# The experts' first 512 tokens beside the last fifteen units of a state-space scan

## What was changed

The experts' steps are reordered: first the 33 steps of the tokens 0 to 511, then the 33 of the others. From unit 17 on each unit of the scan shares a slot with 2, 2 and 1 steps in turn, so 25 steps lie beside units 17 to 31 and 41 follow. For that the second block, the third block's result for the first two sequences, and their choice of experts are all placed before unit 17. Every pair of experts is now loaded twice, and split twice. The rows of C are written to memory once and come back by DMA, each over all partitions (they were spread by TensorE and copied by ScalarE). The weights' high halves move from VectorE to ScalarE, the activations' low halves from GpSimd to VectorE, the copies of the second block's hidden activations from VectorE to GpSimd, and its weights' high halves too. VectorE's addition of two states in the first 12 units is dropped; TensorE sums both. The products of an activation stay in PSUM. At the start ctx is loaded in two parts, its first half and the convolution first.

```diff
+FIRST = 17
+SLOT_STEPS = (2, 2, 1)
+def steps_of(n):
+    def before(m):
+        units = min(m, UNITS) - FIRST
+        return units // 3 * 5 + (0, 2, 4)[units % 3] + max(0, m - UNITS)
+    return range(before(n), min(before(n + 1), STEPS)) if n >= FIRST else range(0)
+RING = (2, 3, 5, 6)            # PSUM banks for gate and up, in turn
 # SyncE
+            def load_C(n):
+                b, j = n // UPB, n % UPB
+                if n >= CRING:
+                    sp.wait_ge(g_Ch, 2 * (n - CRING + 1))
+                src = crow[NG * j:NG * (j + 1), b * L:(b + 1) * L].partition_broadcast(P)
+                sp.dma_start(Csb[:, n % CRING], src).then_inc(d_C[n % CRING], 16)
+            def load_experts(k):
+                if k >= 2:
+                    sp.wait_ge(g_gu, k - 1)
+                    sp.wait_ge(g_dp, k - 1)
+                sp.dma_start(raw[k % 2][:, :], experts_in[k % TURNS]).then_inc(d_raw[k % 2], 16)
...
+            for n in range(FIRST, SLOTS):
+                for k in steps_of(n):
+                    if k + 2 < STEPS:
+                        load_experts(k + 2)
+                    if k + 2 == TURNS:
+                        write_rows(1)
+                    if k + 2 < STEPS:
+                        load_rows(k + 2)
+                if n + 3 < UNITS:
+                    load_C(n + 3)
 # GpSimd
+            for n in range(FIRST, SLOTS):
+                for i, k in enumerate(steps_of(n)):
+                    if k + 1 < STEPS:
+                        gu_lo(k + 1)
+                        dp_lo(k + 1)
+                    if n < UNITS and i == 0:
+                        times_C(n, 0)
+                if n < UNITS:
+                    times_C(n, 1)
 # ScalarE
+            def gu_hi(k):
+                act.wait_ge(d_raw[k % 2], 16 * (k // 2 + 1))
+                if k >= 2:
+                    act.wait_ge(t_up2, k - 1)
+                nc.scalar.activation(flat(guhi[k % 2][:, :, :, :]), raw[k % 2][:, 0:4 * P], ACT.Copy).then_inc(a_gu, 1)
...
+            for n in range(FIRST, SLOTS):
+                for k in steps_of(n):
+                    act_silu(k)
+                    if k + 1 < STEPS:
+                        gu_hi(k + 1)
+                    act_hi(k)
+                    if k + 1 < STEPS:
+                        dp_hi(k + 1)
+                if n + 2 < UNITS:
+                    decay(n + 2)
...
 # VectorE
-            def add_pair(n):
-                dve.wait_ge(g_Ch, 2 * (n + 1) + CREDIT)
-                H0, H1 = (H[:, n % HRING, :, s] for s in range(2))
-                nc.vector.tensor_tensor(H0, H0, H1, ALU.add).then_inc(v_pair, 1)
...
+            for n in range(FIRST, SLOTS):
+                if n < UNITS:
+                    unit_dBu(n)
+                for i, k in enumerate(steps_of(n)):
+                    act_parts(k)
+                    if n < UNITS and i == 0:
+                        unit_scan(n, 0)
+                    act_lo(k)
+                if n < UNITS:
+                    unit_scan(n, 1)
...
 # TensorE
+            for n in range(FIRST, SLOTS):
+                if FIRST < n < UNITS - 1:
+                    spread(n + 1)
+                if n < UNITS + 2 and n > FIRST:
+                    sum_states(n - 2)
...
+                for k in steps_of(n):
+                    gate_up(k)
+                    if k == 1:
+                        to_expert_rows(0)
+                    if k >= 2:
+                        down(k - 2)
```

More of the change, by code:

```diff
@@ L60 @@
 NCOL = 48
[L63 to L74, removed]
+SCAN_B, SCAN_Y = 4, 7
@@ new lines @@
+L0_BANKS = (0, 1, 2, 3, 5, 6)
+RING = (2, 3, 5, 6)
+ACC = ((0, 1), (4, 7))
+FIRST = 17
+SLOT_STEPS = (2, 2, 1)
+TWO_LAST = UNITS
+def steps_of(n):
[3 more added lines that the diff above has]
+    return range(before(n), min(before(n + 1), STEPS)) if n >= FIRST else range(0)
+SLOTS = next(n for n in range(UNITS, UNITS + STEPS) if STEPS - 1 in steps_of(n)) + 1
+L0_USES = ([("xin", 0), ("xin", 1), ("qk", 0), ("xd", 0), ("qk", 1), ("dt", 0), ("dt", 1), ("qk", 2), ("qk", 3)]
+           + [("en", b) for b in range(B)] + [("xin", 2), ("xin", 3)] + [("xt", b) for b in range(B)]
+           + [("attT", b) for b in range(B)] + [("xm", b) for b in range(B)]
+           + [("xd", 1), ("dt", 2), ("dt", 3)] + [("x16", b) for b in range(B)]
+           + [("up", k) for k in range(FT)] + [("dn", 0), ("dn", 1)] + [("up", k) for k in range(FT, 2 * FT)]
+           + [("yT", 0), ("dn", 2), ("hT", 0), ("dn", 3), ("yT", 1), ("hT", 1)])
@@ L99, in build, with place_ring @@
+def place_ring():
+    last = {BANK[use]: use for use in L0_USES}
+    BANK.update({("lg", 0): ACC[0][0], ("WT", 0): ACC[0][1]})
+    BEFORE.update({("lg", 0): last[ACC[0][0]], ("WT", 0): last[ACC[0][1]]})
+    for i, use in enumerate(ring_uses()):
+        bank = RING[i % len(RING)]
+        BANK[use], BEFORE[use], last[bank] = bank, last[bank], use
+place_ring()
 def build(nc, x_in, ctx_in, wqk_in, cols_in, inproj_in, conv_in, xproj_in, dtproj_in, w0_in, w1_in, b1_in,
-          gate_in, experts_in, wrow, out):
+          gate_in, experts_in, wrow, crow, out):
@@ L134, in build @@
         H = sb("H", [P, HRING, 2, NG, L], F32)
-        Csb = sb("Csb", [P, 2, NG, L], F32)
-        zero = sb("zero", [P, P], F32R)
+        Csb = sb("Csb", [P, CRING, NG, L], F32)
+        raw = [sb(f"raw{i}", [P, 4 * P + D], F32) for i in range(2)]
+        xlow = sb("xlow", [ROWS, T], F32)
         l0 = ExitStack()
@@ L143, in build @@
         w1lo = sb("w1lo", [P, FT, D], F32R, l0)
+        one = ExitStack()
+        ctxT = sb("ctxT", [P, B, L + 3], F32, one)
+        winc = sb("winc", [P, 4, D], F32, one)
+        qT = sb("qT", [P, T], F32, one)
+        kT = sb("kT", [P, T], F32, one)
+        one.close()
+        hid = sb("hid", [P, FT, HALF], F32R, l0)
+        pad = sb("pad", [P, 16], F32, l0)
+        two = ExitStack()
+        att = sb("att", [P, B, 2, L], F32, two)
+        two.close()
+        XTr = sb("XTr", [P, 2, T], F32R, l0)
+        three_ = ExitStack()
+        attT = sb("attT", [P, B, 2, L], F32, three_)
+        three_.close()
+        XN16 = sb("XN16", [P, NT, D], F16, l0)
+        e16 = sb("e16", [P, NT, D], F16, l0)
+        four = ExitStack()
+        corr = sb("corr", [P, 2, HALF], F32, four)
+        four.close()
+        hid16 = sb("hid16", [P, 4, HALF], F16, l0)
         b1 = sb("b1", [P, D], F32, l0)
-        sel1 = sb("sel1", [XROWS, 2 * NS], F32, l0)
+        sel1 = sb("sel1", [XROWS, NS], F32, l0)
         negmx = sb("negmx", [P, B, 2], F32, l0)
@@ L271, in _, with store_C, load_rows @@
             sp.dma_start(gate[:, :, :], gate_in).then_inc(d_gate, 16)
[L273 to L288, removed]
+            def store_C(m):
+                sp.wait_ge(a_xlow, m + 1)
+                sp.dma_start(crow[:, tok(m)], xlow[R + NS:ROWS, tok(m)]).then_inc(d_crow, 16)
+                sp.wait_ge(d_crow, 16 * (m + 1))
+            def load_C(n):
[9 more added lines that the diff above has]
+                sp.dma_start(raw[k % 2][:, :], experts_in[k % TURNS]).then_inc(d_raw[k % 2], 16)
+            def load_rows(k):
+                e, rows = k % TURNS, tok(k // TURNS)
+                if k >= 3:
+                    sp.wait_ge(v_act2, k - 2)
+                for i in range(2):
+                    src = wrow[2 * e + i:2 * e + i + 1, rows].broadcast_to([NI, HALF])
+                    sp.dma_start(wb[k % 3][i * NI:(i + 1) * NI, :], src).then_inc(d_wb[k % 3], 16)
             def write_rows(hf):
@@ L386, in gu_lo, with hidden @@
+            def hidden(ks):
+                for k in ks:
+                    pool.wait_ge(a_gelu, k + 1)
+                    if k >= FT:
+                        pool.wait_ge(t_dn, 2)
+                    nc.gpsimd.tensor_copy(hid[:, k % FT], hid16[:, k % 4]).then_inc(g_hid, 1)
+            def gu_lo(k):
+                pool.wait_ge(a_gu, k + 1)
+                i = k % 2
                 nc.gpsimd.tensor_tensor(flat(gulo[i][:, :, :, :]), raw[i][:, 0:4 * P], plain(flat(guhi[i][:, :, :, :])),
@@ L426, in _, with dp_lo @@
-            for k in range(AHEAD):
-                single(k)
-            with pool.Fori(0, (TURNS - AHEAD) // 2) as q:
-                double(0, 2 * q + AHEAD, 4 * q + AHEAD)
-                double(1, 2 * q + (AHEAD + 1), 4 * q + (AHEAD + 2))
-            double(0, TURNS - 1, STEPS - AHEAD - 2)
-            for k in range(STEPS - AHEAD, STEPS):
-                single(k)
+            def dp_lo(k):
+                pool.wait_ge(a_dp, k + 1)
+                nc.gpsimd.tensor_tensor(dplo[k % 3][:, :], raw[k % 2][:, 4 * P:], plain(dphi[k % 3][:, :]),
+                                        ALU.subtract).then_inc(g_dp, 1)
@@ new lines, in _ @@
+            for n in range(FIRST):
+                for c in range(2):
+                    times_C(n, c)
+                hidden({5: range(0, 3), 6: range(3, 6), 7: range(6, 8), 9: range(8, 12), 11: range(12, 16)}.get(n, ()))
+                if n == 15:
+                    gu_lo(0)
```

(293 more changed lines are left out.)

786 lines of the change are left out of this document (226 added, 560 removed).

## What the kernel has to compute

```python
# block 3: scan (u, dt, B, C come from ctx; d_inner 256, 16 states)
def step(state, inp):
    d, b, c, u = inp
    dA = exp(d[..., None] * A)
    state = state * dA + (d * u)[..., None] * b[:, None, :]
    y = einsum('bdn,bn->bd', state, c)
    return state, y
y = (y + D * x) * silu(z)          # z is layernorm of the running x
# block 4: 64 experts of width 64, top 8 by logits, and one shared expert
logits = x @ gate_w.T              # x is layernorm of the running x
W = zeros.at[rows, topi].set(softmax(topv))
gate, up = split(einsum('nh,eih->nei', x, gu_w))
out = einsum('nei,ehi->nh', silu(gate) * up * W[:, :, None], dp_w)
out = out + sigmoid(x @ sh_gate1_w.T) * shared_expert(x)
```

## The kernel as it stood

| | before |
|---|---|
| median of 3 runs | 559.64 us (558.31 to 626.07) |
| span of the profiled execution | 556.4 us |
| TensorE matmuls busy | 460.4 us (83%), 1872 |
| VectorE busy | 370.8 us (67%) |
| ScalarE busy | 247.4 us (44%) |
| GpSimd busy | 297.3 us (53%) |
| mean granted TensorE clock | 0.910 of full speed |
| DMA | 38.91 MB, mean 70 GB/s |

### One profiled run, no edit

The page is one execution under the profiler, slowest core; times in us unless marked ns, Lnnn a source line. Parts: engine busy times, 40 slices in busy tenths (PEclk is TensorE's granted clock), DMA queues, the critical chain, the costliest instruction groups (busy, mean ns, idle before and its releaser), DMA issues.

```text
span 556.4 us, 6532 instructions
## 1 busy us (share of the span) xinstructions
PE 460.4 (83%) x1872; PEld 338.0 (61%) x1872; DVE 370.8 (67%) x558; ACT 247.4 (44%) x430; POOL 297.3 (53%) x231
## 2 busy tenths in 40 slices
PE   3797775468569764469989999999999999999995
PEld 1356443246336533335767888888888888888873
DVE  2769999999999999996874433434434434334572
ACT  4688495657467466242542232332332332332321
POOL 3335255356457854676555455455455465565572
PEclk9988957879777977879979999999999999999997
DMA  8000000000000100002325343353354344343241
GB/s 320 20 0 2 0 1 0 0 1 2 0 0 1 57 1 0 2 0 84 109 87 160 102 132 97 101 132 99 99 132 106 92 132 107 91 132 112 96 152 38
DMA packets 15100, 38.91 MB, mean 70 GB/s; under 512 B 2398, under 2 KB 4454, under 8 KB 14698
## 3 DMA queue, kind: packets, MB, share of 16 engines
q1 hardware_dynamic: 14650, 37.09, 23.2%
q10 hardware_dynamic: 432, 1.60, 0.9%
HBM read 37.36 MB, written 1.32 MB: 70 GB/s over the span
## 4 chain that ended last, share of the span: by engine, by line
PE 51%; DVE 35%; issue 6%; DMA 2%; ACT 2%; POOL 1%; SPq 1%; POOLq 0%; DVEq 0%
PE PS L1212 15%; PE PS L1214 15%; PE PS L1213 15%; DVE H L715 10%; DVE H L706 6%; DVE H L722 4%; DVE hid L744 3%; DVE XN L675 2%; DVE stats L664 2%; DMA wqk<-in_wqk 1%; PE PS L1002 1%; PE PS L1101 1%; DVE act L861 1%; PE PS L1140 1%; PE PS L1022 1%
## 5 line engine op out<-in xcount | busy, mean ns | idle before, releaser
L375 POOL TENSOR_TENSOR H<-H,Csb 128x512 f32<-128x512 f32 x64 | 112.5, 1777 | 103.1 <-DVE H L715 103.1
L398 POOL TENSOR_TENSOR alo<-act,ahi 128x512 fp32r<-128x512 f32 x66 | 85.8, 1299 | 121.9 <-ACT ahi L619 121.9
L856 DVE TENSOR_TENSOR sil<-PS,sil 128x512 f32<-128x512 f32 x66 | 45.6, 691 | 140.9 <-PE PS L1214 140.9
L619 ACT ACTIVATE ahi<-act 128x512 fp32r<-128x512 f32 x66 | 41.7, 632 | 153.9 <-DVE act L861 151.7
L1212 PE MATMUL PS<-XThi,guhi 128*128 128x512 f32 x264 | 106.3, 403 | 2.3 <-POOL gulo L386 2.3
L1214 PE MATMUL PS<-XThi,gulo 128*128 128x512 f32 x264 | 104.5, 396 | 0.0
L1213 PE MATMUL PS<-XTlo,guhi 128*128 128x512 f32 x264 | 104.0, 394 | 0.0
L715 DVE TENSOR_TENSOR_SCAN H<-dA,H 128x512 f32<-128x512 f32 x64 | 86.5, 1393 | 1.2
L1076 PE MATMUL PS<-xd,sel 104*128 104x256 f32 x64 | 19.8, 399 | 64.4 <-DVE H L706 64.4
L1101 PE MATMUL PS<-H,ident 128*128 128x512 f32 x104 | 65.1, 749 | 0.0
L1076 PEld LDWEIGHTS PS<-xd,sel 104*128 104x128 f32 x64 | 12.6, 237 | 79.1 <-DVE H L706 78.2
(11 more groups left out here) (144 smaller groups left out, 668.4 us busy)
## 6 DMA issues: line engine op xcount, KB each, us to landing
raw<-in_experts SPq DMA_DIRECT2D x39, 384.0 KB, 4.0
wb<-wrow SPq DMA_DIRECT2D x54, 256.0 KB, 3.9
wb<-wrow SPq DMA_DIRECT2D x24, 128.0 KB, 2.9
X<-in_x ACTq DMA_DIRECT2D x1, 1024.0 KB, 8.5
silz<-in_w SPq DMA_DIRECT2D x1, 1024.0 KB, 9.0
attT<-in_w SPq DMA_DIRECT2D x1, 1024.0 KB, 11.2
out<-X SPq DMA_DIRECT2D x4, 256.0 KB, 2.5
ctxT<-in_ctxT SPq DMA_DIRECT2D x1, 512.0 KB, 6.0
```

The costliest lines, as they stand in the source:

```text
L375: nc.gpsimd.tensor_tensor(H[:, j % HRING, c], H[:, j % HRING, c], Csb[:, j % 2], ALU.mult).then_inc(g_Ch, 1)
L398: nc.gpsimd.tensor_tensor(alo[s][:, :], act2[s][:, :], plain(ahi[s][:, :]), ALU.subtract).then_inc(g_alo, 1)
L856: nc.vector.tensor_tensor(sil[s][:, :], PS[:, UP], sil[s][:, :], ALU.mult).then_inc(v_act1, 1)
```

## Forecast, written ahead of the run

It took VectorE to bound the scan and TensorE the experts, with steps filling TensorE's slack beside the scan. Its terms were 168 us to unit 17, 145 shared, 180 for 41 steps and 12 for turn and end: 505 us, range 474 to 540.

## Timing with the edit

Slower: a run takes 18.9% more time than it did.

The changed kernel takes 664.73 us (median of 4 runs, 663.67 to 666.29) against 558.97 us for the kernel before: slower, ratio 1.189 with a 95% interval of 1.186 to 1.193. The profiled execution spans 664.5 us against 556.4. One time of before, 626.07 us, is a disturbed run, and the ratio leaves it out.

What follows compares the result with a forecast made beforehand.

Steps and rivals of the forecast that it cites:

- 145 us for the shared slots: Units 17 to 31 with 25 steps beside them: 145 us in all, 49 us more than the units alone.
- 192 us for the rest: After the shared slots: 41 steps left at 4.4 us, 180 us, plus 12 us for the turn and the end.
- I take 29 us for three units: Shared slots: three units with five steps take 29 us, against about 26 us of TensorE and 21 us of GpSimd work.
- forecast 55 (200 against 145): Shared stretch: 145 us, where the units' 96 us and the 25 steps' 104 us sum to 200 us.
- 96 us forecast: Scan: the last fifteen units alone take some 96 us.
- The strongest way to be slower: Slots as sums of parts (200 us), later steps 5 us (205 us): 585 us; slower by over 2% had chance 0.08.
- My 4.4 us for those steps: The 41 steps after the shared slots: 4.4 us each, 180 us.
- the loop that I gave for it: Later steps: six matmuls 1.38, silu 0.60, high half about 0.63, low half 1.31; 3.9 us before four handoffs.
- The stage ahead of unit 17: Start to unit 17: left at 168 us, as VectorE loses 20.4 and 16.5 us and about 20 us comes in.
- The turn to the second half: After the first half's steps: turning to the second half and the end together cost 12 us.

## Review

### Why the prediction was wrong

I forecast 505 us and a clear gain; the kernel takes 664.7 us and is slower. Split at the same points, the forecast was 168 us to unit 17, 145 us for the shared slots and 192 us for the rest; the trace has 215.0, 234.4 and 215.1.

**The main cause is the sharing itself.** With everything else of the change kept and the steps taken out from beside the units, the kernel took 592.5 us instead of 664.7: the sharing, with what was placed for it, costs 72 of the 106 us by which the change is slower. Three units and five steps took 47.8 us in shared slots; apart they are worth 34.7 us (units 4.5 us apart, steps 4.24 us apart).

**The step that failed** was "I take 29 us for three units". I had looked for the loop that sets a slot and named gate products, silu, high halves and low halves, with GpSimd's product with C in the way. I took TensorE to be free to run ahead, and did not follow its queue over a slot's end. There the spread for the next unit stands in front of the next gate products, and it waits for VectorE's dBu, which VectorE issues only when the slot before is finished. So every slot began anew: dBu, spread, sum, gate products, VectorE's products, high half, scan, dBu. TensorE waited 65.7 us for dBu in the shared stretch, and in each of the three slots read its clock was at the lower level after the gap (0.43 us for a gate product instead of 0.23). With the gate products put ahead of the spread, and nothing else changed, the kernel took 606.7 us, the wait fell to 14.2 us and the stretch from 234.4 to 177.0 us.

**A second term was left out**: the tables. In each slot ScalarE goes from silu to the exponentials of the scan and back, two loads of 1.28 us. In the order as it was they were hidden: without them the kernel took 659.9 us, 4.9 us less. With the order mended they counted: 606.7 us fell to 591.1 (one run, the experts without their silu). Then three slots in the middle of the stretch took 29.8 us. The 29 us were thus the size of three plain slots without the queue's ring and without the loads, neither of which I had in the sum.

The whole stretch, however, took 168.4 us even then, and not the 145 us forecast: the last slots also carry the third sequence's result, and three of them took 38.0 us. Apart, the units (73.1 us from unit 17 to the first step) and 25 steps of 4.24 us are 179 us. So the mended sharing saved some 11 us where I had forecast 55 (200 against 145), unit 17 began 7.6 us later for it, and the kernel of 591.1 us is level with the 592.5 us of the one without sharing. The units alone were mis-sized too: 96 us forecast, 73 measured once the other work lies ahead of them.

The Trainium skill, ScalarE: Activation LUTs, section What ACT_TABLE_LOAD costs, gives a switch as about 1,283 ns of load and about 1,380 ns of drain. The load agrees with the changed kernel's trace (1,283 ns each). The drain does not show in the slot that was read: the instruction before the load ends at 303.86 us, the load runs from 303.87 us for 1.28 us, and ScalarE's activation starts 0.02 us behind it, at 305.17 us; and 26 loads taken away in the mended order gave back 15.6 us (one run), 0.6 us each.

**The strongest way to be slower was named, but too mildly.** I had priced a slot as the sum of its parts and the later steps at 5 us, 585 us in all. The slots came out at more than the sum, 234.4 us against 179. In a ring, where each step waits for the one before it, what counts is a step's whole passage through TensorE, VectorE and ScalarE, and not the 4.2 us in which steps follow each other when TensorE works ahead. The other half of that case was wrong: with the doubled loads a step took 4.24 us where the experts run alone (between 546 and 631 us), against 4.15 before. My 4.4 us for those steps was a little too much; the loop that I gave for it had a low half of 1.31 us, which is GpSimd's time, where VectorE took 0.69, and left out VectorE's two products of 0.70 us each.

**The stage ahead of unit 17 was mis-sized**, 168 us forecast and 215.0 measured. VectorE did lose work there (133.8 us busy before unit 17, against 146.3), but its idle time rose from 20 to 81 us. Even without the sharing unit 17 begins at 205.1 us, 38.8 us later than before the change; units 17 to 31, with less beside them, win back 16.4 us, and the steps and the second half's routing after them lose 11.3 (317.2 us from unit 31 on, against 305.9). That is the 33.7 us by which this kernel's span of 590.1 us exceeds 556.4.

Part of the 215.0 us is the same mistake at the seam: right before unit 17 VectorE stood still for 9.3 us, waiting for transposes of the first half's expert weights that stood in TensorE's queue behind the gate products of the first two steps. In the kernel without sharing, where the transposes come first, that wait is 1.2 us, which is most of the 9.9 us between 215.0 and 205.1. What holds the rest of the first stage back is not settled. A second bank for the spread of B removed most of VectorE's waits for it (21.4 to 2.3 us) and changed nothing in the time (664.3 us), as other waits took their place; the second block gave up a bank for it. Moving the routing beside units 17 to 25 brought unit 17 forward by 11.2 us and gave nothing in the end (594.5 us), because VectorE was nearly full there (82 of 89 us). That the second block's chain, now packed ahead of unit 17, is too long to be hidden was only argued; no run took it apart.

**The turn to the second half** was forecast, with the end, at 12 us. In the trace the 15 steps from 449.4 to 546.5 us take 6.5 us each instead of 4.24, some 34 us more. It is not an effect of the sharing: without it the first nine steps after the scan are about as slow, 7.1 us each (278.2 to 342.0 us). These steps lie beside the last sequences' results and the second half's choice of experts; which of their waits sets the time, no run took apart.

### What to carry to other kernels

When two stages are to run side by side, write down each engine's queue over one full turn, across its seam, and follow the wait of the first instruction in it; an instruction that waits for the other stage must not stand in front of the work that was to fill the gap. Price a shared turn as a ring first and as the busiest engine only when the ring is shown to be open. Before the stages are interleaved, measure the same kernel with them one after the other: here that version was 72 us faster than the shared one, and the shared one only drew level with it when its order was mended and the table loads were gone.

### What was not expected of the hardware

The gaps cost twice: after 4.2 us without work the four passes of a sum took 3.41 us and a gate product 0.43 us, where they take 1.72 and 0.23 us in the mended order at a granted clock of 1.00. VectorE's scan of 512 columns was 95 ns shorter on average (1,298 against 1,393) and GpSimd's product with C 255 ns shorter (1,522 against 1,777) than before the change. Neither comes with the change as a whole: without the sharing the means are 1,422 and 1,627 ns. In the changed kernel two products in a row took 3.43 us (from 304.62 us) and single ones 1.27 to 1.30 us; why, no run shows.
